# Merging the stages around two feed-forward layers, and a second attention on half-height stacks

### What is the reference?

```python
x = x + ln(memory_attention(ln(x)))              # 16 heads of 128, segments of 64, running memory
x = x + ln((silu(n @ Wg.T) * (n @ Wu.T)) @ Wd.T)  # n = ln(x); hidden width 1024
qkv = ln(x) @ w_qkv.T + b_qkv                     # 16 heads of 16
scores = q @ k.T / sqrt(16) + causal              # 2048 x 2048 a head
x = x + ln(softmax(scores) @ v @ w_out.T + b_out)
# last layer: weights are int32, W = (wq - 128) * scale[:, None]
x = x + ln((silu(n @ Wg.T) * (n @ Wu.T)) @ Wd.T)  # n = ln(x)
```

### Which lines change?

The residual, feed-forward and projection stages become one (`phase_front`), the output projection and last feed-forward another (`phase_back`). In both, the norms, transposes and projections of neighbouring chunks are placed between the eight hidden blocks of a chunk; weights are handed over already transposed by the host, so that TensorE no longer turns them, and are split into hi and lo by ACT and POOL. The reciprocal root of a norm is a power on POOL in place of a root on ACT. The feed-forward output is read by the norm from PSUM, without a copy. The integer gate and up weights are loaded and centred during attention, their scales applied to gate and up results.

In the attention, q and k have two float32r parts and three products: 48 rows of a stack, 50 with the maxima. Two heads stand in the two halves of the partitions, and their matmuls are issued one after the other. The row scores go through three banks; the diagonal mask is added by two small matmuls a head, and VectorE takes one maximum a bank. Weighing is split into halves of 256 columns. The order is chunk, then group.

```diff
+H1 = 16
+HD = 16
+QB = T // P
+SIDES = 2
+SIDE = P // SIDES
+PAIRS1 = H1 // SIDES
+TERMS = ((0, 0), (0, 1), (1, 0))
+SCORE_ROWS = HD * len(TERMS)
+PARTS = 2
+STACK = SCORE_ROWS + PARTS
...
+    def gate_up(self, pe, n, j):
+        w = self.weights
+        b = self.take(pe, ("ffn", n, j))
+        if n == 0:
+            w.gate_up_wait(pe, j)
+        x_hi, x_lo = self.xt[n % 2]
+        for w_hi, w_lo, ps in ((w.gate_hi, w.gate_lo, self.gate_ps), (w.up_hi, w.up_lo, self.up_ps)):
+            for k in range(KD):
+                for i, (a, x) in enumerate(((w_hi, x_hi), (w_hi, x_lo), (w_lo, x_hi))):
+                    last = pe.matmul(ps[:, b, :], a[:, k, j * P:(j + 1) * P], x[:, k, :],
+                                     start=(k == 0 and i == 0), stop=(k == KD - 1 and i == 2))
+        last.then_inc(self.gate_up_ready, 1)
+
+    def down(self, pe, n, j):
+        w = self.weights
+        if n == 0:
+            w.down_wait(pe, j)
+        if j == 0:
+            reach(pe, self.y_read, n)
+        pe.wait_ge(self.hidden_lo_ready, FB * n + j + 1)
+        for r in range(R):
+            at = slice(r * P, (r + 1) * P)
+            for i, (h, d) in enumerate(((self.hidden_hi, w.down_hi), (self.hidden_hi, w.down_lo), (self.hidden_lo, w.down_hi))):
+                last = pe.matmul(self.y_tile(r), h[:, j % 2, at], d[:, j, :], start=(j == 0 and r % 2 == 0 and i == 0),
+                                 stop=(j == FB - 1 and i == 2), skip_group_check=True)
+        last.then_inc(self.down_done, 1)
...
+            turn("in", 0)
+            for n in range(CHUNKS):
+                pe.wait_ge(turned.lo_ready, KD * (use("in", n) + 1))
+                for j in range(FB):
+                    ffn.gate_up(pe, n, j)
+                    if j >= LAG:
+                        ffn.down(pe, n, j - LAG)
+                    elif n > 0:
+                        ffn.down(pe, n - 1, FB + j - LAG)
+                    if j == 4 and n > 0:
+                        turn("next", n - 1)
+                    if j == 6:
+                        if n > 0:
+                            project(n - 1, "q")
+                        if n + 1 < CHUNKS:
+                            turn("in", n + 1)
+                if n > 0:
+                    project(n - 1, "k")
+                    project(n - 1, "v")
+            for j in range(FB - LAG, FB):
+                ffn.down(pe, CHUNKS - 1, j)
+            turn("next", CHUNKS - 1)
+            for kind in "qkv":
+                project(CHUNKS - 1, kind)
...
+            def out_1(c):
+                dve.wait_ge(ffn.down_done, FB * (c + 1))
+                post.statistics(dve, ffn.y_tile, c)
+                last = post.apply(dve, c, lambda r: y_normed[:, r, :], ffn.y_tile)
+                last.then_inc(y_normed_ready, 1)
+                dve.wait_ge(y_normed_ready, steps[0] + 1)
+                stand_alone(dve, ffn.y_read)
...
+            def take(slot):
+
+                n = place_of[slot]
+                if n >= 3:
+                    kind, which = slots[n - 3]
+                    pe.wait_ge({"rows": rows_read, "max": max_read, "out": out_read}[kind], which + 1)
+                return rows_ps[:, n % 3, :]
...
+                banks = [take(("rows", 4 * t + 2 * hp + side)) for side in range(SIDES)]
+                diagonal = kc == c
+                for side in range(SIDES):
+                    rows = slice(side * SIDE, side * SIDE + SCORE_ROWS)
+                    last = pe.matmul(banks[side][:, 0:width], q_stack[rows, c % 2, pair, r * P:(r + 1) * P],
+                                     k_stack[rows, pair, kc * CHUNK:kc * CHUNK + width], start=True, stop=True)
+                if diagonal:
+                    for half in range(2):
+                        for side in range(SIDES):
+                            rows = slice(side * SIDE, (side + 1) * SIDE)
+                            last = pe.matmul(banks[side][:, r * P:(r + 1) * P], eye[rows, half, :], mask[rows, half, :],
+                                             start=False, stop=half == 1, skip_group_check=True)
+                last.then_inc(rows_scored, 1)
...
+                for side in range(SIDES):
+                    rows = slice(side * SIDE, side * SIDE + STACK)
+                    last = pe.matmul(keyed_ps[:, hp, side, off_of(s):CHUNK], k_stack[rows, 2 * g + hp, kb * P:(kb + 1) * P],
+                                     q_stack[rows, c % 2, 2 * g + hp, off_of(s):CHUNK], start=True, stop=True)
                 last.then_inc(keyed_scored, 1)
...
-            def weigh(s):
+            def weigh(s, half):
...
+                middle = CHUNK // 2
+                low, high = (off_of(s), middle) if half == 0 else (max(off_of(s), middle), CHUNK)
+                if low >= high:
+                    return
...
+            def reduce_rows(t, hp):
+                c, g, r, kc = M_STEPS[t]
+                width = CHUNK if kc < c else (r + 1) * P
+                dve.wait_ge(rows_scored, 2 * t + hp + 1)
+                for side in range(SIDES):
+                    bank = rows_ps[:, place_of["rows", 4 * t + 2 * hp + side] % 3, 0:width]
+                    dve.reduce_max(maxima[:, side, hp, r, kc:kc + 1], bank, AX_X).then_inc(rows_read, 1)
...
+            turn_att(0)
+            project(0)
+            turn_x(0)
+            for n in range(CHUNKS):
+                pe.wait_ge(turned.lo_ready, KD * (use("in", n) + 1))
+                for j in range(FB):
+                    ffn.gate_up(pe, n, j)
+                    if j >= LAG:
+                        ffn.down(pe, n, j - LAG)
+                    elif n > 0:
+                        ffn.down(pe, n - 1, FB + j - LAG)
+                    if n + 1 < CHUNKS:
+                        if j == 1:
+                            turn_att(n + 1)
+                        if j == O_AFTER:
+                            project(n + 1)
+                        if j == 6:
+                            turn_x(n + 1)
+            for j in range(FB - LAG, FB):
+                ffn.down(pe, CHUNKS - 1, j)
...
+        turned = ctx.enter_context(ExitStack())
+        core.hold_xt(nc, turned, "core")
...
+        turned.close()
...
-            weights = FfnWeights(nc, layer, core, "ffn0_weights", w_gate0, w_up0, w_down0)
-            phase_residual(nc, core, x, memory_att, weights, "res0")
-            phase_ffn(nc, core, "ffn0", weights, ahead=qkv_weights)
-        with ExitStack() as layer:
...
+                v_ones = attention.enter_context(nc.sbuf_tensor("v_ones", [P, QB, H1, 2 * HD], F32))
+                phase_front(nc, core, x, memory_att, v_ones, w_gate0, w_up0, w_down0, w_qkv, b_qkv, q_parts, k_parts)
+                raw = [layer.enter_context(nc.sbuf_tensor(f"raw_{n}", [P, KD, F], I32, side="right")) for n in ("gate1", "up1")]
+                mixed = layer.enter_context(nc.sbuf_tensor("mixed", [P, TILES, D], F32, side="right"))
                 stacks = Stacks(nc, attention, q_parts, k_parts)
-                phase_qkv(nc, core, values, qkv_weights, b_qkv, q_parts, k_parts, stacks)
-                phase_attention(nc, core, mixed, values, stacks, out_weights)
-            weights = FfnWeights(nc, layer, core, "ffn1_weights", w_gate1, w_up1, w_down1, (gate_scale, up_scale, down_scale))
-            phase_attention_out(nc, core, mixed, out_weights, b_out, weights)
-            phase_ffn(nc, core, "ffn1", weights, out=out)
+                phase_attention(nc, core, mixed, v_ones, stacks, raw, (w_gate1, w_up1), side_eye, side_mask)
+            phase_back(nc, core, mixed, raw, gate_scale, up_scale, w_down1, down_scale, w_out, b_out, out)
...
+_TURNED = ["L0_ffn_w_gate", "L0_ffn_w_up", "L0_ffn_w_down", "L1_attn_w_qkv", "L1_attn_w_out",
+           "L1_ffn_gate_w", "L1_ffn_up_w", "L1_ffn_down_w"]
```

More of the change, by code:

```diff
@@ L183, with __init__ @@
 class Ahead:
-    def __init__(self, nc, ctx, name, parts):
-        m = Mem(nc, ctx, name)
+    def __init__(self, nc, ctx, name, parts, side=None):
+        m = Mem(nc, ctx, name, side)
         self.tiles = [m.sb(n, shape) for n, shape, source in parts]
@@ L274, in _ @@
                 turn.pe_turn(pe, c)
[L277 to L309, removed]
@@ L312 @@
[L312 to L386, removed]
@@ new lines, with __init__, act, pool @@
+LAG = 2
+PIECES = 4
+class FfnWeights:
+    def __init__(self, m, gate, up, down):
+        self.gate_hi, self.gate_lo = m.sb("gate_hi", [P, KD, F], F32R), m.sb("gate_lo", [P, KD, F], F32R)
+        self.up_hi, self.up_lo = m.sb("up_hi", [P, KD, F], F32R), m.sb("up_lo", [P, KD, F], F32R)
+        self.down_hi, self.down_lo = m.sb("down_hi", [P, FB, D], F32R), m.sb("down_lo", [P, FB, D], F32R)
+        self.hi_ready, self.lo_ready = m.sem("w_hi_ready"), m.sem("w_lo_ready")
+        self.pieces = []
+        for q in range(PIECES):
+            at = slice(q * F // PIECES, (q + 1) * F // PIECES)
+            self.pieces.append((gate[:, :, at], self.gate_hi[:, :, at], self.gate_lo[:, :, at]))
```

(208 more changed lines are left out.)

1132 lines of the change are left out of this document (521 added, 611 removed).

### What does the profiler show before the change?

How to read it: one execution, slowest core, us unless ns; L and a number is a source line. 1 busy time by engine, 2 the same in 40 slices (tenths; PEclk the granted TensorE clock), 3 DMA queues, 4 the chain that set the end, 5 groups by cost and what they waited for, 6 DMA issues and landing times. The chain is left out here.

```text
span 1986.4 us, 36286 instructions
## 1 busy us (share of the span) xinstructions
PE 1723.4 (87%) x11248; PEld 1278.3 (64%) x11248; DVE 1302.0 (66%) x4080; ACT 1102.4 (55%) x2359; POOL 451.8 (23%) x758
## 2 busy tenths in 40 slices
PE   2999999999999999998389966798989999964997
PEld 2899988888989989997278854132322323234886
DVE  5777777777767777775724465887877878438233
ACT  3776776767766767774234532055556655642343
POOL 1222222222222222221022302211211212132232
PEclk9999999999999999999589977599989989977999
DMA  4000010000100000000400015600500400020000
GB/s 131 29 4 3 3 46 2 4 3 9 41 5 3 5 13 5 1 3 3 151 17 0 0 44 143 73 1 1 65 1 10 56 1 1 2 67 0 1 22 21
DMA packets 42437, 49.41 MB, mean 25 GB/s; under 512 B 7057, under 2 KB 35633, under 8 KB 42289
## 3 DMA queue, kind: packets, MB, share of 16 engines
q1 hardware_dynamic: 42288, 47.56, 10.6%
HBM read 36.85 MB, written 10.50 MB: 24 GB/s over the span
## 5 line engine op out<-in xcount | busy, mean ns | idle before, releaser
L1697 ACT ACTIVATE att_probs<-att_keyed_ps 128x1024 f32<-128x1024 f32 (+3 forms) x320 | 270.5, 895 | 238.6 <-PE att_keyed_ps L1645 237.9
L1630 PE MATMUL att_rows_ps<-stacks_k,stacks_q 96*128 96x512 bf16 (+3 forms) x640 | 243.9, 387 | 50.2 <-DVE att_maxima L1720 20.9
L1720 DVE TENSOR_REDUCE att_maxima<-att_rows_ps 128x1 f32<-128x512 f32 x384 | 250.5, 703 | 50.4 <-PE att_rows_ps L1630 48.1
L1630 PEld LDWEIGHTS att_rows_ps<-stacks_k,stacks_q 96*128 96x128 bf16 x640 | 62.7, 98 | 277.6 <-DVE att_maxima L1720 161.9
L840 POOL TENSOR_TENSOR mem_weighted_memory<-mem_from_memory,mem_beta 128x512 f32<-128x512 f32 x64 | 81.5, 1273 | 585.0 <-ACT mem_from_memory L1037 585.0
L1645 PE MATMUL att_keyed_ps<-stacks_q,stacks_k 99*128 99x512 bf16 (+3 forms) x640 | 173.3, 359 | 1.9 <-ACT att_probs L1697 1.2
L1037 ACT ACTIVATE mem_from_memory<-mem_read_ps,mem_inv_den 64x128 f32<-64x128 f32 x512 | 144.1, 356 | 42.0 <-DVE mem_inv_den L1136 39.1
L912 PE MATMUL mem_read_ps<-mem_memory,mem_sigma 128*128 128x129 f32 x1024 | 141.5, 280 | 22.3 <-DVE mem_memory L1157 16.2
L1661 PE MATMUL att_out_ps<-att_probs,att_v_ones 128*32 128x512 f32 (+3 forms) x1280 | 153.0, 551 | 7.6 <-POOL att_probs L1582 6.2
L521 POOL TENSOR_TENSOR ffn_hidden_lo<-ffn_hidden,ffn_hidden_hi 128x512 fp32r<-128x512 f32 x64 | 82.7, 1292 | 308.9 <-ACT ffn_hidden_hi L498 308.9
L922 PE MATMUL mem_update_ps<-mem_neg_delta,mem_sigma_k 64*128 64x128 f32 x1024 | 147.8, 285 | 3.3 <-DVE mem_neg_delta L1141 3.1
(11 more groups left out here) (252 smaller groups left out, 4490.7 us busy)
## 6 DMA issues: line engine op xcount, KB each, us to landing
stacks_q<-q_parts SPq DMA_DIRECT2D x18, 256.0 KB, 15.0
stacks_k<-k_parts SPq DMA_DIRECT2D x18, 256.0 KB, 16.8
q_parts<-qkv_parts SPq DMA_DIRECT2D x24, 128.0 KB
k_parts<-qkv_parts SPq DMA_DIRECT2D x8, 384.0 KB, 4.0
in_x<-L_attn_x SPq DMA_DIRECT2D x4, 512.0 KB, 5.9
raw_k<-L_attn_Wk SPq DMA_DIRECT2D x4, 512.0 KB, 5.1
raw_q<-L_attn_Wq SPq DMA_DIRECT2D x4, 512.0 KB, 5.8
raw_v<-L_attn_Wv SPq DMA_DIRECT2D x4, 512.0 KB, 6.5
```

The lines of the kernel that those rows point to most:

```text
L1630: pe.matmul(rows_ps[:, h % 2, 0:width], q_stack[0:MAX_ROW, g % 2, c, h, r * P:(r + 1) * P], k_stack[0:MAX_ROW, g % 2, h, kc * CHUNK:kc * C ...
L1697: act.activation(probs[:, s % 2, hp, :, off:CHUNK], keyed_ps[:, hp, :, off:CHUNK], ACT.Exp).then_inc(exped, 1)
L1720: last = dve.reduce_max(to[:, kc + 1:kc + 2], ps, AX_X)
```

### How long did it take before?

| what | value |
|---|---|
| median of three runs | 1989.12 us (1986.83 to 1989.6) |
| the profiled execution, its own span | 1986.4 us |
| PE, DVE, ACT, POOL busy, share of the span | 87%, 66%, 55%, 23% |
| row maxima of one 512-column bank, DVE | 703 ns, 384 of them |
| exponentials of one 128x1024 pair of banks, ACT | 1023 ns, 224 of them |
| hidden_lo on POOL, 128x512 | 1292 ns, 64 of them |

### Did it help?

The kernel now needs 3.8% more time.

The kernel got slower: 2059.68 us (median of 4 runs, 2055.5 to 2083.83) against 1989.36, a ratio of 1.0381 with a 95% interval of 1.0326 to 1.0437. The profiled execution's span was 2056.4 us. Medians here are over all executions of a kernel, while ratios leave out an execution that took over 1.5% longer than the fastest of the same kernel.

What follows compares the result with a forecast made beforehand. Around the feed-forward layers chains, not an engine, were taken to bound the kernel; in attention VectorE had most work, TensorE near its limit. Savings 42 + 11 + 20 + 35 = 108 gave 1881 us, 1830 to 1930 in 8 of 10.

Steps and rivals of the forecast that it cites:

- the first merged stage: Residual, feed-forward and projection: chains hidden behind the feed-forward's matmuls save 42 us at the residual stage, 11 at the projection.
- the attention's sum: Second attention: VectorE, with most work, loses 93 us and gains 45, 48 less; TensorE near its limit, so 35 saved.
- its 25 us: Residual stage: shrinks from 67 us to about 25, its first chunk's chain, the part left exposed.
- The 11: Projection, 74 us before: 33 of matmuls, about 20 of tail, some 10 of transposes and waits remain; 11 us saved.
- The tail, put at about 20 us: Projection: the last chunk's tail stays exposed after the matmuls, about 20 us.
- the 33: Projection: its 192 matmuls cost 33 us at the feed-forward's pace of 118 in 20 us.
- The second merged stage: Output stage, 73 us before: about 28 of start and 25 of projections and waits remain; 20 us saved.
- the wait that the forecast had named: Output stage: a chunk's down products wait until VectorE has read the previous output from PSUM; within the 25 us.
- The way to be slower that was named: Attention: float32r halves gain nothing, mask matmuls and bank waits stretch 160 steps by 0.9 us; 2060 us; slower 0.07.

### Why was the prediction wrong?

The forecast was 1881 us; 2059.68 was measured, 179 us off, on the other side of the time before. By the two traces the second attention missed its forecast by 128 us (35 to be saved, 93 lost), the first merged stage by 26 (53 to be saved, 27 saved) and the second by 27 (20 to be saved, 6.5 lost).

**The main cause is TensorE's clock in the second attention.** Its score matmuls went from 96 and 99 rows of the array to 48 and 50 in each half, and the granted clock from 0.96 to 0.80 in the steady part and to 0.51 in the tail, though TensorE was busy for more of the time there (435.83 of 462 us against 398.41 of 437, and 60.85 of 66 against 35.34 of 40). With all 64 rows of each half in use, the rows added to q being zeros, the clock was 0.97 and 0.96 and the kernel took 1991.41 us, 68 less, with the same number of matmuls of the same columns. The other way round, the kernel before with 48 of its 96 and 99 rows fell to 0.60 and took 2195.32 us, 206 more. In the two traces a low clock often went with little work: of the 99 whole slices of 20 us in the trace before, the clock was below 1.00 in 14 of the 17 in which TensorE was busy for less than 16 us, and in 12 of the other 82; in the trace after it was 0.84 from 1180 to 1190, and 0.50 in the next 10 us, in which TensorE did nothing. But busy time does not settle it: 30.00 of 30 us busy, at 0.50. What the chip counts is not settled. Rows in use moved the clock both ways, but the two halves together hold 96 and 100 rows, as many as the stack before, so a count of rows alone does not tell the two kernels apart. Issuing each pair of key scores twice, on the same 50 rows, raised it in the tail to 0.95 and took 29 us off the kernel; weighing in one piece raised it in the tail to 0.92 in one trace, with no gain in time that its runs show.

**The step that failed** is the attention's sum: 48 us less work for VectorE, of which 35 would be saved because TensorE is near its limit too. It was made with the clock of the kernel before, and this is its main fault: the sum had no term for the clock. At the clock that the change itself brought, the steady attention took 455.6 us in place of 432.0 and the tail 65.3 in place of 41.5: 35 forecast as a gain, 47 measured as a loss in these two parts.

The 48 us were too many as well. VectorE was busy for 388.85 us of the attention before and for 371.08 after, 18 less. The sum multiplied counts by mean durations, but these instructions overlap, as in these lines of the trace before (start and duration): four maxima took 2.59 us, where four times 703 ns are 2.81, and a readout lies under the next maximum.

```profile
1340.00 2.59 DVE L1720 TENSOR_REDUCE att_maxima<-att_rows_ps 128x1 f32<-128x512 f32 x4 [0.61 <-PE att_rows_ps L1630]
...
1501.12 0.08 DVE L1724 DVE_READ_ACCUMULATOR2_ANT att_maxima<- 128x1 f32 x1
1501.12 0.42 DVE L1723 TENSOR_REDUCE att_maxima<-att_rows_ps 128x1 f32<-128x256 f32 x1
```

Nor had VectorE the most work: in the steady attention before it was busy for 339.64 of 437 us, TensorE for 398.41. With all rows filled the steady attention did take 401.7 us, 30 less than before, which looks like the 35 forecast; but between the same matmuls VectorE's busy time fell only from 339.09 to 331.05 us, and TensorE's from 394.43 to 373.94. The agreement does not bear out the sum.

**The lead of the attention was not in the sum.** From the first row score to the first key score went 99.9 us in place of 54.0. For 38.81 of them VectorE waited for the split of maxima, and that for transfers of 4 KB that were queued behind the loads of all keys and two weights. With the loads of the last two chunks' keys and of these weights issued after the first maxima instead, the wait was 8.0 us and the kernel took 2024.63 us, 35 less. With full rows as well it took 1963.25 us, 0.988 of the time before: the two causes are separate and between them account for 96 us. Even so the attention took 520.0 us against 527.5 before, 7.5 less and not 35. What holds the rest stays open.

**The first merged stage** was forecast to save 42 us at the residual stage and 11 at the projection, 53 up to the first row score, and saved 27 (259.9 against 287.1). The start came near its 25 us: from the last output product of the memory attention to the first gate product went 29.0 us, against 59.6 before. The 11 did not come: from there to the first row score went 230.9 us against 227.5. The tail, put at about 20 us, was too small a term: from the last down product at 1158 to the first row score at 1200 went 42 us, of which the last chunk's projection, a quarter of the 33, is about 8 at the forecast's pace. The last of its matmuls started at 1183, and TensorE then waited 17 us for the stacks of the first heads, which are loaded only after the last parts have been stored, where the kernel before had loaded the first two chunks ahead.

**The second merged stage** was forecast to save 20 us, with about 28 of start and 25 of projections and of waits left of 73, and cost 6.5 (235.3 against 228.8). The start did shrink, if not to 28: from the last weighing to the first gate product went 41.7 us against 82.1. From there to the end went 193.6 us against 146.7, 47 more where 25 had been forecast: TensorE was busy for 159.82 us there (1862 to 2056), against 135.82 before (1839 to 1987), and it also stood idle for 22 us more. Its longest waits were 11.2 us for normalised rows and 5.8 for the reading of the previous output, the wait that the forecast had named. Part of the start is in these lines of the trace after, in order of time with start and duration, of the first chunk's normalisation:

```profile
1847.64 1.01 POOL L1001 TENSOR_TENSOR back_pre_rstd<-back_pre_var_eps,core_minus_half 128x4 f32<-128x4 f32 x1 [4.19 <-DVE back_pre_var_eps L997]
1848.63 5.37 POOL L1936 TENSOR_SCALAR back_raw_down<-back_raw_down 128x2048 f32<-128x2048 int32 x1
1848.69 10.68 DVE L1006 TENSOR_SCALAR back_xn<-core_x,back_pre_mean_var,back_pre_rstd 128x256 f32<-128x256 f32 x4 [1.13 <-POOL back_pre_rstd L1001]
1854.09 4.49 POOL L1938 TENSOR_TENSOR back_raw_down<-back_raw_down,back_down_scales 128x2048 f32<-128x2048 f32 x1
```

Four normalisations took 10.68 us, where one takes 0.41 us by its median: about 9 us more, while GpSimd centred and scaled the down weights. The four ended just after GpSimd's second instruction (1848.69 + 10.68 = 1859.37 against 1854.09 + 4.49 = 1858.58). That GpSimd's work held VectorE up is the author's estimate from these times; no run took this apart.

**The way to be slower that was named** gave 2060 us, and 2059.68 came, but by another way: it had the two halves gain nothing side by side and each step stretched by waits for banks. In the trace after, from 1744 to 1748 and at a clock of 1.00, a pair of 512-column key scores gave way to the next matmuls after 0.33 to 0.37 us, against 0.43 before. Nor did waits stretch the steps: in the steady attention TensorE stood idle for 26 of 462 us, against 39 of 437 before, and with the rows filled that part was shorter than before. The agreement in the number is chance.

### What carries over to other kernels?

When a change makes matmuls use fewer rows of the array, or packs them so that TensorE has less to do, price it at both values that the clock took here, 1.00 and 0.50: the granted clock of a stretch belonged to the code that ran in it, in the steady attention 0.96 before, 0.80 after and 0.97 with all rows. Where a stack has spare rows anyway, filling them with zeros cost little here and can be tried in a few lines: at a clock of 1.00 a pair of 512-column row scores gave way to the next matmuls after 0.44 us with 48 rows and 0.43 with 64, and the clearing took 7 us once. When the work of an engine is to be compared, take its busy time in a stretch, and not counts times mean durations, which here made 48 us out of 18. On a queue that carries bulk loads, look for the small transfer behind them that closes a loop between engines, and issue the bulk after it, which here took VectorE's wait from 38.81 to 8.0 us.

### What was not expected of the hardware?

- TensorE was busy for 30.00 of 30 us and the granted clock stayed at 0.50.
- Zeros helped: with q's spare rows zero, 64 rows in place of 48 and 50 took the steady clock from 0.80 to 0.97.
- More work was faster: 640 matmuls with no use took the kernel from 2059.68 to 2030.76 us.
- A VectorE normalisation of 128x256, 0.41 us by its median, took up to 5.46 us beside GpSimd's work on 128x2048.
